# Queries stored by chunk, keys by token tile, and 14 of 36 weight units handled ahead of the projection blocks, in a fused attention and gated feed-forward kernel

## The chip, the cores and the metric

The kernel runs on all 8 cores of one Trainium2 chip. Each core computes 2 of the 16 sequences; the cores exchange nothing. The metric is device time in microseconds (us) of one execution, that of the slowest core. Engine names: PE (TensorE), DVE (VectorE), ACT (ScalarE), POOL (GpSimd), SP (SyncE, which only issues DMAs here). Each engine runs its own list of instructions in order and waits on semaphores.

## The reference

```python
def attn(x, Wqkv, bqkv, Wproj, bproj, gamma):      # x: (16, 2048, 1024) f32
    qkv = x @ Wqkv + bqkv
    q, k, v = jnp.split(qkv, 3, axis=-1)
    attn = jnp.einsum('bqd,bkd->bqk', q, k) / math.sqrt(d)
    attn = attn * mask[None, :, :]     # gamma**(i-j) or 0 inside blocks of 128, else 1
    attn = jax.nn.softmax(attn, axis=-1)
    out = jnp.einsum('bqk,bkd->bqd', attn, v)
    return out @ Wproj + bproj

def ffn(x, w_gate, w_up, w_down):                  # int32 weights, 3072 hidden
    wg, wu, wd = (w.astype(f32) / 127.0 for w in (w_gate, w_up, w_down))
    h = jax.nn.silu(einsum('bsd,hd->bsh', x, wg)) * einsum('bsd,hd->bsh', x, wu)
    return einsum('bsh,dh->bsd', h, wd)

x = x + attn(layernorm(x), ...)
x = x + ffn(layernorm(x), ...)
```

## The kernel before

One core works on 4096 rows of x (2 sequences) in eight blocks `st` of 512 rows (`TA`; four tiles of 128). All large products are computed by a two-by-two block scheme with seven products in place of eight (`NPR = 7`, "positions" `pos`): some operands of a position are a plain block, others a sum or difference of two blocks (the tables `LEFT` and `RIGHT`). Operands are split in a high and a low 16-bit part (`_hi`, `_lo`), and three matmuls take the place of one f32 product (two in the feed-forward).

The stages, in PE's order:

- **Fold.** Wq and Wk are multiplied into one matrix (`m_hi`, `m_lo`), Wv and Wproj into another (`wv_hi`, `wv_lo`), so that scores need x and one product of x, and values leave the attention already projected. The second half has eight groups `d`. Beside it the feed-forward weights are prepared: 36 units `w` of 128 x 2048 int32 values in DRAM. For one unit POOL issues a load with a cast to bf16 (`load_unit`), DVE forms five sums of its quarters (`weight_unit`), and SP stores these to `wgu_scr` or `wd_scr` (`store_w_sums`). The two quarters that a position needs as they are ("raw blocks") are copied from DRAM to DRAM with the cast, by POOL's queue. Units 0 to 14 (`NFOLD = 15`) are handled in the fold stage, in two buffers `fbuf` and a ring of eight buffers `fsum`; the others, three per block, in one buffer `wbuf`. A load on `wbuf` waits until all sums of the unit before it are stored.
- **Projection blocks**, `st` = 0 to 7. PE runs 16 slots of 24 matmuls in each: slots 0 to 7 make queries (`L2053`, 512 columns moving), 8 to 15 values (`L2070`). Behind slots 3, 6, 9 and 12 (`TR_AT`) PE transposes one normalised tile of the next block (`tr_xn(st+1, j)`, `L1857`), which DVE's `norm(st+1, j)` leaves in `xnA`. ACT and DVE split the transposed tile into `xnf_hi` and `xnf_lo` (`split_xn`). POOL forms the sums for keys, queries and values (`k_sums`, `q_sums`, `v_sums`); ACT rounds them, DVE forms the low parts (`sums_lo`, `query_lo`), SP stores them in DRAM (`store_k`, `store_q`, `store_v`; `store_k_direct` stores plain blocks of `xnf`). POOL's `load_unit` and DVE's `weight_unit` stand between these by hand.
- **Attention**, eight blocks `b` of 512 queries. Scores run 28 steps (four key blocks times seven positions); SP loads key tiles in a ring of four and the block's queries `qs_hi`, `qs_lo` per position. Values run seven positions of four tiles `vb` in a ring of five. PE's order is scores 0, scores 1, values 0, scores 2, values 1 and so on; during values of block a SP also loads the first key tiles (position 1) and the queries (from position 2) of block a+2.
- **Feed-forward**, eight blocks of 512 rows, which read `wgu_scr` and `wd_scr`.

SP's list is one hand-written order of all loads and stores, so a store that waits for its data holds back whatever stands behind it; the same holds for a load on POOL and the sums behind it. The lines that matter below: `store_k_direct` L414, `store_q` L438, `store_w_sums` L445, `load_q` L455, SP's fold and block loops L548 to L594, `load_unit` L727, POOL's block loop from L798, DVE's block loop from L1568, `scores` L1921, the query slots L2046 to L2056.

## Time and profile before

| what | value |
|---|---|
| runs shown | 4034.57, 4571.08, 4664.69 us (median 4571.08) |
| the profiled execution | 4027.55 us |
| its span on the slowest core | 4026.0 us (the eight cores: 3993.3 to 4026.0) |
| PE busy | 3886.2 us, 97% |
| DVE, POOL, ACT busy | 2369.8, 1634.2, 1142.5 us |
| DMA queues, share of 16 engines | SP's queue q1 61.9%, POOL's queue q0 5.1% |

The page lists the busy time of each engine, and where an instruction waited, what released it. PE's matmuls overlap, so a busy time of 1.89 us for eight of them goes with a step of 1.73 us to the next eight. The clock of PE stands in tenths of full speed; it is at half speed after some of its waits.

### The profile page before, as it was taken

To read this page: it belongs to the slowest core of one execution; us is meant where nothing else is said; L and a number is where in the kernel's file an instruction comes from. 1 tells how busy PE (TensorE), PEld (TensorE's weight loads), DVE (VectorE), ACT (ScalarE), POOL (GpSimd) and SP (SyncE) were. 2 spreads that over 40 slices of the span, in tenths; PEclk is the share of its full clock that TensorE was granted. 3 is DMA by queue.
4 is the path that set the end of the run, shared out by engine and by line. 5 is a ranking of instruction groups with operands and counts; after the bars stand their busy time and mean duration, and the time that the engine had idled before them with its cause. 6 is when DMAs were issued, how large, how long until landed. Compare 5 with 4: busy or idle time off the path is not lost.

```text
span 4026.0 us, 72998 instructions; the slowest of 8 cores (3993.3 to 4026.0 us)
## 1 busy us (share of the span) xinstructions
PE 3886.2 (97%) x26172; PEld 2567.5 (64%) x26172; DVE 2369.8 (59%) x3054; ACT 1142.5 (28%) x1652; POOL 1634.2 (41%) x1378
## 2 busy tenths in 40 slices
PE   8869999999999999999999999999999999999999
PEld 3424444445767566577574776868586877868585
DVE  4457777774455465465476665647465655656463
ACT  3123333332122022122132332324232333324231
POOL 0135555553154163263264342515152442515152
PEclk9989999999999999999999999999999999999999
DMA  6787777769688788788778755556565655556563
GB/s 175 138 180 175 195 181 201 186 163 207 217 242 249 237 242 249 241 251 256 241 222 246 227 171 178 180 170 193 154 209 155 197 168 182 175 171 188 163 189 116
DMA packets 494343, 792.88 MB, mean 197 GB/s; under 512 B 81315, under 2 KB 224163, under 8 KB 493988
## 3 DMA queue, kind: packets, MB, share of 16 engines
q1 hardware_dynamic: 472676, 738.91, 61.9%
q0 software_dynamic: 15552, 28.32, 5.1%
q10 hardware_dynamic: 5760, 20.97, 1.4%
q8 instruction: 216, 3.54, 0.4%
q14 instruction: 139, 1.14, 0.1%
HBM read 671.11 MB, written 154.68 MB: 205 GB/s over the span
## 4 chain that ended last, share of the span: by engine, by line
PE 72%; DMA 9%; issue 5%; POOL 5%; DVE 4%; SPq 4%; ACT 2%; DVEq 0%; POOLq 0%; ACTq 0%
PE ps L2116 29%; PE ps L2141 14%; PE ps L1999 12%; PE ps L1932 6%; PE ps L2070 3%; DMA vb_lo<-vl_scr 2%; DMA wgu_scr<-fsum 2%; PE ps L1841 2%; SPq L451 2%; PE ps L2053 1%; DMA kb_lo<-kl_scr 1%; POOL psm L830 1%; POOL p_lo L850 1%; POOL psm L832 1%; DMA wbuf<-wffn 1%
## 5 line engine op out<-in xcount | busy, mean ns | idle before, releaser
L2116 PE MATMUL ps<-xf_hi,wgu 128*128 128x256 bf16 x5376 | 1174.2, 273 | 0.0
L2116 PE MATMUL ps<-xf_lo,wgu 128*128 128x256 f16 x5376 | 1174.2, 273 | 0.0
L1747 DVE TENSOR_TENSOR cb<-cb,ps 128x512 f32<-128x512 f32 x768 | 493.2, 682 | 301.1 <-PE ps L2116 300.7
L2116 PEld LDWEIGHTS ps<-xf_hi,wgu 128*128 128x128 bf16 x5376 | 526.0, 98 | 61.8
L2116 PEld LDWEIGHTS ps<-xf_lo,wgu 128*128 128x128 bf16 x5376 | 526.1, 98 | 61.6
L903 POOL TENSOR_TENSOR hsum<-h 128x256 f32<-128x256 f32 x288 | 201.4, 728 | 885.6 <-DVE h L1757 885.6
L1932 PE MATMUL ps<-qs_hi,kb_hi 128*128 128x256 bf16 x1792 | 490.5, 274 | 20.5 <-DMA kb_lo<-kl_scr 14.8
L2141 PE MATMUL ps<-wdb,hf_hi 128*128 128x512 bf16 x1344 | 509.4, 379 | 0.0
L2141 PE MATMUL ps<-wdb,hf_lo 128*128 128x512 bf16 x1344 | 509.4, 379 | 0.0
L1932 PE MATMUL ps<-qs_lo,kb_hi 128*128 128x256 f16 x1792 | 490.5, 274 | 0.0
L1932 PE MATMUL ps<-qs_hi,kb_lo 128*128 128x256 bf16 x1792 | 490.5, 274 | 0.0
L830 POOL TENSOR_TENSOR psm<-ss 128x256 f32<-128x256 f32 x168 | 156.2, 956 | 531.0 <-ACT ss L1058 531.0
L1757 DVE SCALAR_TENSOR_TENSOR h<-cb,sg 128x512 f32<-128x512 f32 x192 | 318.2, 1657 | 83.4 <-ACT sg L1224 83.3
L1999 PE MATMUL ps<-vb_hi,p_hi 128*128 128x512 bf16 x876 | 332.6, 380 | 13.7 <-DMA vb_lo<-vl_scr 13.5
L1999 PE MATMUL ps<-vb_lo,p_hi 128*128 128x512 f16 x876 | 332.7, 380 | 0.0
L1999 PE MATMUL ps<-vb_hi,p_lo 128*128 128x512 bf16 x876 | 332.5, 380 | 0.0
L1771 DVE SCALAR_TENSOR_TENSOR ob<-ps,ob 128x512 f32<-128x512 f32 x192 | 120.0, 684 | 354.4 <-PE ps L2141 354.4
L914 POOL TENSOR_TENSOR hf_lo<-hsum,hf_hi 128x1280 f16<-128x1280 f32 x96 | 252.2, 2627 | 145.3 <-ACT hf_hi L1198 145.3
L1431 DVE TENSOR_TENSOR ss<-ss,ps 128x512 f32<-128x512 f32 x256 | 165.1, 682 | 196.1 <-PE ps L1932 141.6
L1544 DVE SCALAR_TENSOR_TENSOR ob<-ps,inv,ob 128x512 f32<-128x512 f32 x160 | 111.1, 744 | 225.8 <-PE ps L1999 221.4
L2141 PEld LDWEIGHTS ps<-wdb,hf_lo 128*128 128x128 f16 x1344 | 131.5, 98 | 154.8
L2141 PEld LDWEIGHTS ps<-wdb,hf_hi 128*128 128x128 bf16 x1344 | 131.5, 98 | 154.3
(201 smaller groups left out, 5807.4 us busy)
## 6 DMA issues: line engine op xcount, KB each, us to landing
...
wdb<-wd_scr SPq DMA_DIRECT2D x168, 512.0 KB, 3.9
...
xsA<-x SPq DMA_DIRECT2D x32, 512.0 KB, 6.0
x_scr<-ob SPq DMA_DIRECT2D x32, 512.0 KB, 5.4
```

Of the source, the lines that this page charges most:

```text
L830: e.tensor_tensor(dst[:, k, :], blocks[:, b1, :], blocks[:, b2, :], OP.add).then_inc(p_ok, 1)
L903: e.tensor_tensor(hsum_c[:, k, :], h32_c[:, b1, :], h32_c[:, b2, :], op).then_inc(hs_ok, 1)
L914: e.tensor_tensor(hfl_c[:, 2:7, i, :], hsum_c[:, :, :], hfh_c[:, 2:7, i, :], OP.subtract).then_inc(hl_ok, 1)
L1431: e.tensor_tensor(o, o, BANKS[use % NBANK], op).then_inc(sv_ok, 1)
L1747: e.tensor_tensor(cb[:, cs], cb[:, cs], BANKS[bank % NBANK], op).then_inc(gu_v, 1)
L1757: e.scalar_tensor_tensor(h32_c[:, bs, :], cb_c[:, bs, 1, :], 1.0 / (127.0 * XS), sg_c[:, bs, :], OP.mult, OP.mult).then_inc(h_ok, 1)
L1771: e.scalar_tensor_tensor(o, BANKS[b % NBANK], sign / 127.0, o, OP.mult, OP.add).then_inc(o_ok, 1)
L1932: ins = e.matmul(bank[:, m * TH:(m + 1) * TH], k[n % KRING][:, k0:k0 + 128], q[:, q0:q0 + TH], start=(c == 0 and l == 0), stop=(c == DH - ...
L1999: ins = e.matmul(BANKS[(use + j) % NBANK], p[:, pos, i, js], w[:, d0:d0 + 512], start=(i == 0 and l == 0), stop=(i == NK - 1 and l == 2))
L2070: ins = e.matmul(bank, x[:, t:t + 128], w[:, c:c + 512], start=(p == 0 and dc == 0), stop=(p == 2 and dc == DC - 1))
L2116: ins = e.matmul(BANKS[b % NBANK][:, m * TH:(m + 1) * TH], wgu[slot][:, m * 512 + c * 128:m * 512 + (c + 1) * 128], x[:, x0:x0 + TH], star ...
L2141: ins = e.matmul(BANKS[(b + j) % NBANK], hx[:, h0:h0 + 128], wdb[v % DRING][:, (i % 4) * 512:(i % 4 + 1) * 512], start=(i == 0 and l == 0) ...
```

## The change

Four things change.

1. **Layouts in DRAM and SBUF.** `qh_scr`, `ql_scr` become one contiguous array per block and chunk c (four chunks of 128 partitions x 1792), so a store of a chunk has rows of 3584 bytes where it had 896 rows of 512 bytes, and a load fetches a chunk (448 KB) where it fetched a position (256 KB). Only the second block's queries are still loaded by position (`load_second_q`, rows of 512 bytes), since their room comes free by position. Scores wait for all four chunks (`wait_queries`). `xnf_hi`, `xnf_lo` are laid out by token tile, so the plain key blocks are stored in rows of 1 KB and not of 256 bytes; the query slots then read their 512 moving columns as four runs of 128.
2. **Raw blocks from SBUF.** Fold units are 14, and their raw blocks are stored by SP from `fbuf` (`store_w_raw`) instead of copied by POOL; the load of unit w waits also for the raw stores of unit w-2. The other 22 units are dealt out to the blocks as (3, 3, 3, 3, 3, 3, 4, 0) and keep the copies.
3. **Order.** The last fold unit's stores stand behind the first key stores on SP; in each block POOL's first unit load stands behind the second `q_sums`, DVE's first `weight_unit` of the block behind `norm(st+1, 1)` and a part of the next queries, and SP's stores of units ahead of `store_v`.
4. The store of `cq` counts on the semaphore `kd_out`, on which SP's first key loads wait. Queries of blocks 2 to 7 are loaded in value positions 2 and 3 instead of 2 to 5.

```diff
-    qh_scr = nc.dram_tensor("qh_scr", [NST, 128, NPR, DH, TH], BF16, kind="Internal").ap()
+    qh_scr = nc.dram_tensor("qh_scr", [NST, DH, 128, NPR * TH], BF16, kind="Internal").ap()
...
-        xnfh_c = xnf_hi.rearrange("p (x c t) -> p x c t", x=2, c=DC)
+        xnfh_c = xnf_hi.rearrange("p (x j c t) -> p x j c t", x=2, j=NSUB, c=DC)
...
-        FOLD_UNITS = (1, 2, 2, 2, 2, 2, 2, 2)
+        FOLD_UNITS = (1, 2, 2, 2, 2, 2, 2, 1)
+        BLOCK_UNITS = (3, 3, 3, 3, 3, 3, 4, 0)
...
+            def store_w_raw(w):
+                side = LEFT if w < 2 * NP else RIGHT
+                e.wait_ge(wl_in[w % 2], 16 * (w // 2 + 1))
+                for pos in range(NPR):
+                    if isinstance(side[pos], int):
+                        e.dma_start(out=weight_home(w, pos), in_=fbuf[w % 2][:, half(side[pos])]
+                                    ).then_inc(wraw_out[w % 2], 16)
...
-            def load_q(b, pos):
+            def load_q(b, c):
                 if b > 0:
-                    e.wait_ge(sp_mm, NPS * b - NPR + pos + 1)
+                    e.wait_ge(sp_mm, NPS * b)
                 for dst, src in ((qs_hi, qh_scr), (qs_lo, ql_scr)):
-                    e.dma_start(out=dst[:, pos * DH * TH:(pos + 1) * DH * TH].rearrange(
-                                    "p (c t) -> p c t", c=DH),
-                                in_=src[b, :, pos, :, :]).then_inc(q_in[pos], 16)
+                    e.dma_start(out=dst[:, c * NPR * TH:(c + 1) * NPR * TH], in_=src[b, c]
+                                ).then_inc(q_in[c], 16)
...
                 for w in fold_units(d):
-                    store_w_sums(w)
+                    if w < NFOLD - 1:
+                        store_w_raw(w)
+                        store_w_sums(w)
...
                     store_k_direct(0, 1)
+                    store_w_raw(NFOLD - 1)
+                    store_w_sums(NFOLD - 1)
                 else:
+                    store_w_sums(block_units(st - 1)[-1])
                     store_v(st - 1, 1)
-                    store_w_sums(NFOLD + 3 * st - 1)
...
-                    e.wait_ge(kd_out, 128 * NST)
+                    e.wait_ge(kd_out, 128 * NST + 16)
...
                 if more:
+                    store_w_sums(units[1])
                     store_v(st, 0)
-                    store_w_sums(units[1])
...
-                        if 2 <= pos and c % 2 == 0 and b + 1 < NST and 2 * (pos - 2) + c // 2 < NPR:
+                        if pos in (2, 3) and c % 2 == 0 and b + 1 < NST:
                             load_q(b + 1, 2 * (pos - 2) + c // 2)
...
                 elif w < NFOLD:
                     e.wait_ge(wsum_ok, 5 * (w - 1))
+                    e.wait_ge(wraw_out[w % 2], 32 * (w // 2))
...
-                    if isinstance(side[pos], int):
+                    if isinstance(side[pos], int) and w >= NFOLD:
...
                 q_sums(DH * st)
-                if more:
-                    load_unit(units[0])
...
                 q_sums(DH * st + 1)
+                if more:
+                    load_unit(units[0])
                 q_sums(DH * st + 2)
...
-                    weight_unit(units[0])
                     norm(st + 1, 1)
                 query_lo(n + 2, (0, 1))
+                if more:
+                    weight_unit(units[0])
...
-                    e.wait_ge(q_in[pos], 32 * (b + 1))
+                    wait_queries(b, pos)
...
-                                ins = e.matmul(bank, w[:, c:c + 128],
-                                               x[:, xb + dc * TA:xb + (dc + 1) * TA],
+                                ins = e.matmul(bank.rearrange("p (j t) -> p j t", j=NSUB),
+                                               w[:, c:c + 128], x[:, st % 2, :, dc, :],
```

The order shows three places of the move. On POOL, at the start of block 1, the kernel before has these rows (`qtmp` are the sums of queries, `wbuf` the unit's load, `wgu_scr<-wffn` its two raw copies):

```order
L721 TENSOR_SCALAR vareps<-mv 128x4
L724 TENSOR_TENSOR rstd<-vareps,mhalf 128x4
L774 TENSOR_TENSOR qtmp<-qF_69 128x256 x3
L777 TENSOR_TENSOR qtmp<-qF_69 128x512
L738 DMA wbuf<-wffn 128x2048
L742 DMA wgu_scr<-wffn 128x512 x2
L774 TENSOR_TENSOR qtmp<-qF_70 128x256 x3
L777 TENSOR_TENSOR qtmp<-qF_70 128x512
L774 TENSOR_TENSOR qtmp<-qF_69 128x256 x3
L777 TENSOR_TENSOR qtmp<-qF_69 128x512
```

and the changed kernel these:

```order
L743 TENSOR_SCALAR vareps<-mv 128x4
L746 TENSOR_TENSOR rstd<-vareps,mhalf 128x4
L797 TENSOR_TENSOR qtmp<-qF_69 128x256 x3
L800 TENSOR_TENSOR qtmp<-qF_69 128x512
L797 TENSOR_TENSOR qtmp<-qF_70 128x256 x3
L800 TENSOR_TENSOR qtmp<-qF_70 128x512
L761 DMA wbuf<-wffn 128x2048
L765 DMA wgu_scr<-wffn 128x512 x2
L797 TENSOR_TENSOR qtmp<-qF_69 128x256 x3
L800 TENSOR_TENSOR qtmp<-qF_69 128x512
```

The load and its copies moved behind the second group of query sums.

On DVE, in the same block, the kernel before has (`qo_lo` queries, `wsum` and `wbuf` the five sums of a unit, `xnA` and `xsA` the two instructions of `norm`):

```order
L1344 TENSOR_TENSOR qo_lo_85<-qF_70,qo_hi_83 128x256 x2
L1305 TENSOR_TENSOR xnf_lo<-ps,xnf_hi 128x8x128
L1344 TENSOR_TENSOR qo_lo_85<-qtmp,qo_hi_83 128x512
L1344 TENSOR_TENSOR qo_lo_85<-qtmp,qo_hi_83 128x768
L1357 TENSOR_TENSOR wsum_73<-wbuf 128x512
L1357 TENSOR_TENSOR wsum_74<-wbuf 128x512
L1357 TENSOR_TENSOR wsum_75<-wbuf 128x512
L1357 TENSOR_TENSOR wsum_76<-wbuf 128x512
L1357 TENSOR_TENSOR wbuf<-wbuf 128x512
L1292 TENSOR_SCALAR xnA<-xsA,mv,rstd 128x1024
L1297 SCALAR_TENSOR_TENSOR xsA,cq<-xnA,wc_b 128x1024
```

and the changed kernel:

```order
L1373 TENSOR_TENSOR qo_lo_85<-qF_70,qo_hi_83 128x256 x2
L1334 TENSOR_TENSOR xnf_lo<-ps,xnf_hi 128x1024
L1373 TENSOR_TENSOR qo_lo_85<-qtmp,qo_hi_83 128x512
L1373 TENSOR_TENSOR qo_lo_85<-qtmp,qo_hi_83 128x768
L1322 TENSOR_SCALAR xnA<-xsA,mv,rstd 128x1024
L1327 SCALAR_TENSOR_TENSOR xsA,cq<-xnA,wc_b 128x1024
L1373 TENSOR_TENSOR qo_lo_84<-qF_69,qo_hi_82 128x256 x2
L1386 TENSOR_TENSOR wsum_73<-wbuf 128x512
L1386 TENSOR_TENSOR wsum_74<-wbuf 128x512
L1386 TENSOR_TENSOR wsum_75<-wbuf 128x512
L1386 TENSOR_TENSOR wsum_76<-wbuf 128x512
L1386 TENSOR_TENSOR wbuf<-wbuf 128x512
```

The five sums moved behind the norm and behind the first part of the next queries.

On SP, at the end of the fold stage, the kernel before has (`fsum` the stores of unit sums, `kh_scr`, `kl_scr` the key stores of block 0, those from `ko` being the key sums):

```order
L451 DMA wgu_scr<-fsum_96 128x512
L451 DMA wgu_scr<-fsum_97 128x512
L419 DMA kh_scr<-xnf_hi 128x4x128
L419 DMA kl_scr<-xnf_lo 128x4x128
L419 DMA kh_scr<-xnf_hi 128x4x128
L419 DMA kl_scr<-xnf_lo 128x4x128
L426 DMA kh_scr<-ko_hi 128x5x512
L426 DMA kl_scr<-ko_lo 128x5x512
L419 DMA kh_scr<-xnf_hi 128x4x128
L419 DMA kl_scr<-xnf_lo 128x4x128
L419 DMA kh_scr<-xnf_hi 128x4x128
L419 DMA kl_scr<-xnf_lo 128x4x128
```

and the changed kernel:

```order
L460 DMA wgu_scr<-fsum_95 128x512
L422 DMA kh_scr<-xnf_hi 128x512
L422 DMA kl_scr<-xnf_lo 128x512
L422 DMA kh_scr<-xnf_hi 128x512
L422 DMA kl_scr<-xnf_lo 128x512
L428 DMA kh_scr<-ko_hi 128x5x512
L428 DMA kl_scr<-ko_lo 128x5x512
L422 DMA kh_scr<-xnf_hi 128x512
L422 DMA kl_scr<-xnf_lo 128x512
L422 DMA kh_scr<-xnf_hi 128x512
L422 DMA kl_scr<-xnf_lo 128x512
L451 DMA wgu_scr<-fbuf_94 128x512 x2
```

Ahead of the key stores stand now the stores of 13 units where 15 stood, each with a pair of raw stores (`fbuf`) more, and the last unit's stores follow behind the keys. The key rows are 128x512 where they were 128x4x128.

## Rows read from the trace of the kernel before

**Rows 1.** The page: span, then busy us, share and instructions of each engine

```profile
span 4026.0 us, 72998 instructions; the slowest of 8 cores (3993.3 to 4026.0 us)
...
PE 3886.2 (97%) x26172; PEld 2567.5 (64%) x26172; DVE 2369.8 (59%) x3054; ACT 1142.5 (28%) x1652; POOL 1634.2 (41%) x1378
```

**Rows 2.** Waits of PE, 0 to 320 us: line, released by: us, times, longest

```profile
PE ps L1857 <- DVE xnA L1292: 33.6, 3, 20.8
```

**Rows 3.** Timeline of PE, 120 to 330 us: start, us, instruction [idle before, releaser]

```profile
252.28 3.57 PE L2053 MATMUL ps<-xnf_hi,m_hi 128*128 128x512 bf16 x8 [14.90 <-DVE wv_lo L1268]
...
301.88 1.94 PE L1857 MATMUL ps<-ident,xnA 128*128 128x128 f32 x8 [20.81 <-DVE xnA L1292]
```

**Rows 4.** Waits of PE, 320 to 960 us

```profile
PE ps L1857 <- DVE xnA L1292: 31.4, 9, 7.9
```

**Rows 5.** Waits of PE, 1100 to 2200 us

```profile
PE ps L1999 <- DMA vb_lo<-vl_scr: 13.5, 15, 3.2
```

**Rows 6.** Stretches: length, busy us of PE, PEld, DVE, ACT, POOL, clock, DMA, GB/s

```profile
1348.00:1359.00 11.00, 9.18 (x43) 3.69 (x42) 2.73 (x4) 0.00 (x0) 0.00 (x0) 1.00 0.98 302
```

**Rows 7.** DMA, 140 to 250 us: queues, then issues with KB each and us to landing

```profile
q0 software_dynamic: 4968, 9.25, 66.7%
q1 hardware_dynamic: 9130, 9.89, 30.8%
...
wgu_scr<-fsum SPq DMA_DIRECT2D x63, 128.0 KB, 12.5
fbuf<-wffn POOLq DMA_DIRECT2D x12, 512.0 KB, 9.1
wgu_scr<-wffn POOLq DMA_DIRECT2D x24, 128.0 KB, 12.2
```

**Rows 8.** Timeline of SP's queue, 120 to 330 us

```profile
277.75 0.84 SPq L426 DMA_DIRECT2D kl_scr<-ko_lo  x1
```

**Rows 9.** Timeline of ACT, 120 to 330 us

```profile
284.10 1.66 ACT L971 CAST ko_hi<-tmp 128x512 bf16<-128x512 f32 x3 [14.03 <-DMA kl_scr<-ko_lo]
```

**Rows 10.** Timeline of DVE, 120 to 320 us

```profile
255.09 3.40 DVE L1357 TENSOR_TENSOR fsum<-fbuf 128x512 bf16<-128x512 bf16 x5
...
264.30 2.34 DVE L1318 TENSOR_TENSOR ko_lo<-tmp,ko_hi 128x512 f16<-128x512 f32 x2
...
296.48 3.01 DVE L1357 TENSOR_TENSOR wsum<-wbuf 128x512 bf16<-128x512 bf16 x4
...
300.81 0.80 DVE L1292 TENSOR_SCALAR xnA<-xsA,mv,rstd 128x1024 f32<-128x1024 f32 x1
```

**Rows 11.** Timeline of POOL, 362 to 462 us

```profile
386.21 0.63 POOL L738 DMA_DIRECT2D wbuf<-wffn  x1 [12.98 <-DMA wgu_scr<-wbuf]
...
449.66 0.60 POOL L738 DMA_DIRECT2D wbuf<-wffn  x1 [4.24 <-DMA wgu_scr<-wbuf]
```

**Rows 12.** Timeline of PE, 362 to 462 us

```profile
399.30 1.94 PE L1857 MATMUL ps<-ident,xnA 128*128 128x128 f32 x8 [7.93 <-DVE xnA L1292]
...
415.74 1.89 PE L2070 MATMUL ps<-wv_lo,xnf_hi 128*128 128x512 bf16 x8
417.47 1.04 PE L1857 MATMUL ps<-ident,xnA 128*128 128x128 f32 x8
```

**Rows 13.** Timeline of PE, 450 to 700 us: transposes behind slot 3

```profile
471.96 1.06 PE L1857 MATMUL ps<-ident,xnA 128*128 128x128 f32 x8 [0.78 <-DVE xnA L1292]
```

**Rows 14.** Timeline of SP's queue, 860 to 1110 us

```profile
939.86 4.38 SPq L568 DMA_DIRECT2D cq_scr<-cq  x1
```

**Rows 15.** DMA issues of the whole run: queue, KB each, us from issue to landing

```profile
cq_scr<-cq SPq DMA_DIRECT2D x1, 16.0 KB, 22.2
```

**Rows 16.** Timeline of PE, 860 to 1110 us

```profile
863.81 1.94 PE L1857 MATMUL ps<-ident,xnA 128*128 128x128 f32 x8 [4.06 <-DVE xnA L1292]
...
977.79 0.27 PE L1932 MATMUL ps<-qs_hi,kb_hi 128*128 128x256 bf16 x1
...
992.40 0.27 PE L1932 MATMUL ps<-qs_hi,kb_hi 128*128 128x256 bf16 x1 [3.96 <-DMA kb_lo<-kl_scr]
```

78 lines of the change are left out of this document (50 added, 28 removed).

## The prediction

> **What bounds the kernel now.** I read the page first [rows 1]: TensorE (PE) is busy 3886 of 4026 us on the slowest core, so all that a change of DMA rows, queues and order can win is the idle 140 us and the half clock behind it; the matmuls stay the same in number and shape. So I asked the trace next what ended PE's waits, and where. Before 320 us PE waits 33.6 us, in three pieces, for `xnA` (VectorE's normalised rows, which PE transposes) [rows 2], and once 14.9 us for `wv_lo` [rows 3]. From 320 to 960 us it waits nine times, 31.4 us, again for `xnA` [rows 4]. From 1100 to 2200 us it waits 13.5 us for value tiles [rows 5]. No edit touches the feed-forward behind that. The change therefore has three places to act: the fold stage, the projection blocks, and the loads of the attention.
>
> The profiled execution took 4027.55 us around a span of 4026.0, and 4034.57 is the run nearest to it. The median shown, 4571.08, belongs to the two disturbed runs of the three; comparisons leave such runs out, so my sum starts from the profiled one.
>
> **Fold stage, the units.** In 140 to 250 us the 16 DMA engines are nearly full: 66.7% of their time is POOL's queue q0, 30.8% SP's queue q1 [rows 7]. q0's share is 73.4 us of all engines for twelve unit loads and 24 raw copies, 6.1 us per unit. q1 moved 9.89 MB in 33.9 us, 3.4 us per MB, so one sum of 0.131 MB costs 0.45 us and five cost 2.2. A unit costs 8.3 us. The copies wrote 24*128 of 9216 KB of q0, one third, 2.0 us per unit; as stores from SBUF on q1 they cost 2*0.45 = 0.9. So a unit falls to 7.2 us. Up to PE's third query slot eleven units (2 to 12) are worked through: at 1.1 us each, 12 us. That is the lower bound if the queue stays full. The upper one is all of PE's waits ahead of that slot, (33.6 - 20.8) + 14.9 = 27.7 us, and the half clock behind them (eight matmuls in 3.57 us at 252.28 where 1.89 is normal [rows 3, 12], 1.7 us, three times: some 5), 32.7. I take 20: the copies landed later (12.2 us) than loads of four times their size (9.1), so a byte of theirs cost more than the third that I charged. **Gain 20, bounds 12 and 32.7**, unless the new wait eats it (rival 2).
>
> **Fold stage, the key store.** The next wait, 20.8 us at 301.88 [rows 3], has a chain: PE waits for `xnA` (300.81), which stands in VectorE's order behind a weight unit (from 296.48, 4.3 us) [rows 10] and behind key sums that ScalarE could begin only at 284.10, having waited 14.0 us for the key store [rows 9]. SP issued that store at 277.75 [rows 8], after the stores of every fold unit. VectorE had those key sums ready at 266.6, 14.3 us after the third slot began (252.28); 3.4 us of that went to unit 13 (255.09) [rows 10]. In the new order the last unit stands behind both key stores and no unit stands ahead of these sums, so I put the store at 11 + 1 us after the slot, where it was 25.5: 13.5 us earlier. With the weight unit moved behind the norm (4.3) the transposes come 17.8 us earlier of the 20.8; some 3 us of wait are left. **Gain 18, bounds 4.3** (the store no earlier) **and 21.7** (all of the wait, and 1.94 us for the transposes where 1.04 is normal).
>
> **Projection blocks.** Each block waits at the transposes behind slot 6. At 386.21 POOL issues a load that waited 13.0 us for the stores of an earlier unit [rows 11]; the sums of the next queries (`q_sums`) stand behind it, ScalarE and VectorE behind those, `norm(st+1, 1)` behind them and behind a weight unit, and PE begins at 399.30, 7.9 us late [rows 12]. The new POOL order puts that load behind `q_sums(DH*st+1)`, and VectorE's weight unit behind the norm. What is late next? The load is no later, its stores still have to land; the weight unit falls into VectorE's wait for the next query slot, and the norm for slot 9 has three slots of room. A second chain limits the transposes behind slot 3: POOL's load at 449.66 waited 4.2 us [rows 11], and the value sums, statistics and `norm(st+1, 0)` come behind it. Those transposes are on time or 0.8 us late now [rows 13], so without help they would be the next wait. But the diff also issues the stores of `units[1]` ahead of `store_v(st, 0)`, so that load should not wait any more, and the chain gains 3 to 4 us.
>
> How much this is: a slot of 24 matmuls takes 3*1.73 = 5.18 us from start to start; 0.16 us of each 1.89 overlap the next, so eight transposes of 1.04 take 0.88 [rows 12]; 16 slots and four sets are 86.4 us. From 301.88 to 863.81 [rows 3, 16] lie six blocks, 561.9 us, so 43.5 us are lost, waits and half clock together. **Gain 41, bounds 28** (2 to 3 us per block come back at slot 3) **and 43.5**. The wide rows of keys and queries take work from SP and the DMA engines here; PE waits for neither, so I count them as nothing; without the POOL and VectorE moves they would only shorten the 13.0 us wait.
>
> **Start of the scores.** Now scores wait for the seven query positions one by one; afterwards the first waits for all four chunks, 3.67 MB, behind 2.1 MB of keys. In the row at 1348 the full DMA engines move 302 GB/s [rows 6], so 5.8 MB take 19 us from SP's first key load, which now waits for the store of `cq` by name: issued at 939.86, 22.2 us to land [rows 14, 15], 962.1. That gives 981 where PE came at 977.8, a wait of 3 to 4 us, while the present 4.0 us wait at 992.40 [rows 16] should go with the shorter query stores. The second set of queries comes in 512-byte rows and costs a little more. **Loss 3, bounds -4 and 8.**
>
> **Value stage.** Queries of the next block came as seven pairs of 256 KB over value positions 2 to 5; now four pairs of 448 KB come in positions 2 and 3: 3.67 MB there, where 2.1 were. DMA is full there (0.98 at 302 GB/s, and PE loses 1.8 of 11 us [rows 6]), so 1.57 MB more are 5.2 us per block if no ring hides it, over six blocks 31; nothing, if the five value tiles read ahead do. The waits that exist say that the ring has no slack, but the later positions get lighter. **Loss 15, bounds 0 and 31.**
>
> **Sum.** 20 + 18 + 41 - 3 - 15 = 61 us: span 3965, time 3966.5, say 3967.
>
> **A rule against it.** The new load of unit w waits until the raw stores of unit w-2 have landed in DRAM. The row shows landings of 12.5 us for stores of that kind in this stage [rows 7]. The Trainium skill ("DMA: Bandwidth & Descriptors", Anatomy of one DMA) says that most of a DMA's fixed 2 us is the wait for the write's receipt, longest towards HBM; the trace agrees that a store lands long after its 0.45 us of work, but far later than 2 us. By the page alone the sum would lose 2 us for each of eleven units, 22 us; by the row's latency it is rival 2.
>
> **Rivals.**
> 1. *More falls.* The fold stage loses 45 of the 54.4 us of its upper bounds, the blocks 43, and the value ring hides the queries: 88 us, 3939. For it: PE has nothing else to wait for. Against: the full DMA row at 1348.
> 2. *The wait on landed raw stores replaces the copies.* Load (9.1) and store (12.5) follow one another on two buffers, so two units take at least 21.6 us, 10.8 each, against twelve in 110 us, 9.2 each, now [rows 7]. Then the units gain nothing: 61 - 20 = 41 us, 3987. Against: with less on q0 both latencies should shrink.
> 3. *Queries collide fully with values*: 31 instead of 15, 3983.
> 4. *Slower: strided matmuls.* Query matmuls now read four runs of 128 columns that lie 2 KB apart in SBUF instead of one run of 512. No row shows a moving operand like it; the nearest is 8 matmuls of 512 in 1.73 us, 216 ns each [rows 12]. There are 8*8*24 = 1536 of them. At 40 ns more apiece the 61 us are gone, at 93 ns the kernel is 2% slower, and at half rate (332 us more) it takes about 4298. For it: only that it is untried; against: each run is 128 neighbouring elements.
>
> On rival 4 the Trainium skill ("SBUF — State Buffer", Door 1: The DMA port swizzle) says that SBUF is read in lines of 16 bytes and that a step to a new line costs only without two hits in each; a run of 256 bytes is 16 whole lines. By it the price is nothing; no run here shows it.
>
> **How the numbers follow.** My forecast, 3947 to 3983: 0.55. Rival 1: 0.22. Rivals 2 and 3, alone or together (3983 to 4003): 0.17. Rival 4: 0.06. Two per cent, about what a measurement of this kernel can tell from no change, is 3947 here: faster 0.22, same 0.55 + 0.17 = 0.72, slower 0.06. The range of 3938 to 4002 takes in the forecast, half of rival 1 and nearly all of rivals 2 and 3.
>
> **What would show it.** Right: `xnA` waits at PE vanish from 320 to 960 us and blocks follow one another in 86 to 88 us; PE begins its third query slot near 232 and the transposes behind slot 6 of block 0 near 264; scores begin near 899; the `vb_lo` waits grow from 13.5 to some 28 us. Wrong: a query slot longer than 5.2 us (rival 4); unit loads that follow the raw stores' landing within a microsecond or two, some 10 us apart (rival 2); a wait behind slot 3 in each block (the value chain); a wait of more than 8 us for `qs_lo` at the start of the scores.

## The result, and the profile after

Runs of the changed kernel took 3993.13, 3994.71 and 3995.20 us; against the kernel before the ratio is 0.9896, with a 95% interval of 0.9868 to 0.9925. That is some 42 us less (1.04% of 4034.57; the two profiled executions lie 34.4 us apart), inside the range of 3938 to 4002 and "within 2%", but 26 us above the 3967 that were forecast. (Executions in which a die ran at a lower clock are left out of every ratio here; of one kernel below, e_order, only such an execution was profiled, so it is read on a core of the other die.)

The page: span and instructions.

```profile
span 3991.6 us, 72946 instructions; the slowest of 8 cores (3966.7 to 3991.6 us)
```

PE's waits from 0 to 320 us: line, what released it, us in total, times, longest.

```profile
PE ps L1889 <- DVE xnA L1322: 5.8, 2, 4.0
```

The same from 320 to 960 us:

```profile
PE ps L2110 <- DVE vF L1365: 10.7, 7, 8.7
PE ps L1972 <- DMA qs_lo<-ql_scr: 6.1, 1, 6.1
```

The same from 1100 to 2200 us:

```profile
PE ps L2039 <- DMA vb_lo<-vl_scr: 27.6, 21, 2.7
```

Before the blocks 5.8 us of waits for `xnA` are left of 33.6 [rows 2]. In the blocks no wait for `xnA` is left where there were nine [rows 4]; a wait of 8.7 us for `vF` (the values that VectorE takes out of PSUM) and one for `qs_lo` come in, and the waits for value tiles doubled [rows 5]. PE's timeline from 120 to 330 us, at the places that the prediction named (start, us, instruction, and in brackets the idle time before it):

```profile
208.57 1.89 PE L2093 MATMUL ps<-xnf_hi,m_hi 128*128 128x512 bf16 x8
210.30 1.89 PE L2093 MATMUL ps<-xnf_lo,m_hi 128*128 128x512 f16 x8
...
232.11 3.49 PE L2093 MATMUL ps<-xnf_hi,m_hi 128*128 128x512 bf16 x8 [13.02 <-DVE wv_lo L1298]
...
264.65 1.94 PE L1889 MATMUL ps<-ident,xnA 128*128 128x128 f32 x8 [4.00 <-DVE xnA L1322]
...
293.64 3.44 PE L2110 MATMUL ps<-wv_hi,xnf_hi 128*128 128x512 bf16 x8 [3.18 <-DVE vF L1365]
```

The same at the end of block 6:

```profile
793.57 1.04 PE L1889 MATMUL ps<-ident,xnA 128*128 128x128 f32 x8
```

The same in block 7 and at the first score:

```profile
903.92 3.57 PE L2110 MATMUL ps<-wv_hi,xnf_hi 128*128 128x512 bf16 x8 [8.70 <-DVE vF L1365]
...
922.40 0.37 PE L1972 MATMUL ps<-qs_hi,kb_hi 128*128 128x256 bf16 x1 [6.05 <-DMA qs_lo<-ql_scr]
```

These are the first query matmuls (their moving operand now four runs of 128), the third query slot, the transposes behind slot 6 of block 0, a value slot of block 0, the transposes behind slot 6 of block 6, a value slot of block 7, and the first score. Set against [rows 3, 16] they split the difference of the two profiled spans, 4026.0 - 3991.6 = 34.4 us, completely:

| stretch on PE | before | after | gain | forecast |
|---|---|---|---|---|
| start to the third query slot | 252.28 | 232.11 | 20.2 | 20 |
| on to the transposes behind slot 6, block 0 | 49.60 | 32.54 | 17.1 | 18 |
| six blocks | 561.93 | 528.92 | 33.0 | 41 |
| on to the first score | 113.98 | 128.83 | -14.9 | -3 |
| on to the end | 3048.2 | 3069.2 | -21.0 | -15 |

The slowest core is core 6 before and core 1 after. With the median of the eight cores for each stretch the gains are 17.9, 17.6, 27.1, -15.1 and -22.6 us: the picture is the same, but part of the 33.0 is a difference between cores (six blocks took 550.2 to 562.2 us before, 525.6 to 531.2 after). The first two places were named to within a microsecond (232 and 264). What failed is the lower half of the table, and, as the runs show, the reason given for the third line.

### The profile page after: what moved, and what is told of

It reads as the page before. It is cut to its first block, busy times and chain, and to the rows that moved or that the text cites. A ratio compares the mean times of both kernels' runs of the same rounds, so it can differ in the third digit from the quotient of the medians.

```text
span 3991.6 us, 72946 instructions; the slowest of 8 cores (3966.7 to 3991.6 us)
## 1 busy us (share of the span) xinstructions
PE 3879.6 (97%) x26172; PEld 2563.1 (64%) x26172; DVE 2380.8 (60%) x3054; ACT 1142.1 (29%) x1652; POOL 1624.0 (41%) x1350
## 4 chain that ended last, share of the span: by engine, by line
PE 75%; DMA 7%; POOL 6%; issue 5%; ACT 3%; DVE 2%; SPq 2%; DVEq 0%; POOLq 0%; ACTq 0%
PE ps L2156 29%; PE ps L2181 15%; PE ps L2039 11%; PE ps L1972 6%; PE ps L2093 6%; PE ps L2110 4%; DMA vb_lo<-vl_scr 3%; PE ps L1873 2%; POOL psm L858 2%; POOL p_lo L878 1%; POOL psm L860 1%; DMA fbuf<-wffn 1%; DMA cq_scr<-cq 1%; PE ps L1903 1%; PE ps L2009 1%
## 5 line engine op out<-in xcount | busy, mean ns | idle before, releaser
L2039 PE MATMUL ps<-vb_hi,p_hi 128*128 128x512 bf16 x876 | 333.7, 381 | 28.3 <-DMA vb_lo<-vl_scr 27.6
```

The lines of the kernel that those rows point to most:

```text
L2039: ins = e.matmul(BANKS[(use + j) % NBANK], p[:, pos, i, js], w[:, d0:d0 + 512], start=(i == 0 and l == 0), stop=(i == NK - 1 and l == 2))
```

## The experiments

Each edits the changed kernel. The runs come from several chips, on which the fastest time of the kernel before lies between 4023.91 and 4040.85 us, more apart than some terms of the sum; so single runs are read by their stages, and by the kernel before on the same chip.

### What carries the blocks

**e_order**: POOL's and VectorE's moves undone.

```diff
                 q_sums(DH * st)
+                if more:
+                    load_unit(units[0])
...
                 q_sums(DH * st + 1)
-                if more:
-                    load_unit(units[0])
...
+                    weight_unit(units[0])
                     norm(st + 1, 1)
                 query_lo(n + 2, (0, 1))
-                if more:
-                    weight_unit(units[0])
```

> The changed kernel with one part undone: POOL's first unit load of a block again behind the first q_sums, VectorE's first weight unit again ahead of norm(st+1, 1). Theory (the prediction): these two moves carry the blocks' gain, so nine or so waits for xnA come back and blocks lie 92 to 97 us apart, not 86.8: 30 to 41 us longer. Rival: the wide rows of keys and queries had shortened the wait for the stores of an earlier unit (13.0 us) by themselves; then less than 12 us longer.

PE's waits from 320 to 880 us (core 0):

```profile
PE ps L2109 <- DVE vF L1365: 2.4, 6, 0.5
```

PE's timeline, the third query slot and the transposes behind slot 6 of block 0:

```profile
233.16 3.57 PE L2092 MATMUL ps<-xnf_hi,m_hi 128*128 128x512 bf16 x8 [10.14 <-DVE wv_lo L1298]
...
273.27 1.94 PE L1888 MATMUL ps<-ident,xnA 128*128 128x128 f32 x8 [10.70 <-DVE xnA L1322]
```

The transposes behind slot 6 of block 6:

```profile
797.59 1.04 PE L1888 MATMUL ps<-ident,xnA 128*128 128x128 f32 x8
```

No wait for `xnA` comes back: six blocks take 524.3 us (273.27 to 797.59). The moves are worth something in block 0 alone: from the third slot to the transposes 40.1 us pass where the changed kernel has 32.5, of which the later blocks give 4.6 back, 3.0 us in all. So the theory fell (the fastest execution took 4008.70 us, the kernel before 4024.15 at least on that chip). Nor was it the wide rows of the queries, by **e_oq**, which also lays the queries out as before (512-byte rows; the diff of the query half of e_lay, below).

> The changed kernel with the query layout undone and the old places of POOL's first unit load and VectorE's first weight unit; the keys keep their wide rows. Theory: it is the query stores (896 rows of 512 bytes twice per chunk) that kept the unit stores back; POOL's first load of a block waits 5 to 13 us again, xnA waits come back, blocks take 91 to 95 us, 25 to 45 us in all. Rival: the keys' 256-byte rows were the burden; then blocks stay within 1 us of 86.8.

It took 3974.10 us; PE waited in its blocks for `vF` alone (2.0 us), and six of them took 526.2 us. **e_lay** then undoes both layouts and keeps all orders.

```diff
-    qh_scr = nc.dram_tensor("qh_scr", [NST, DH, 128, NPR * TH], BF16, kind="Internal").ap()
+    qh_scr = nc.dram_tensor("qh_scr", [NST, 128, NPR, DH, TH], BF16, kind="Internal").ap()
...
-        xnfh_c = xnf_hi.rearrange("p (x j c t) -> p x j c t", x=2, j=NSUB, c=DC)
+        xnfh_c = xnf_hi.rearrange("p (x c t) -> p x c t", x=2, c=DC)
...
-                                ins = e.matmul(bank.rearrange("p (j t) -> p j t", j=NSUB),
-                                               w[:, c:c + 128], x[:, st % 2, :, dc, :],
+                                ins = e.matmul(bank, w[:, c:c + 128], x[:, st % 2, dc, :],
...
-                        if pos in (2, 3) and c % 2 == 0 and b + 1 < NST:
-                            load_q(b + 1, 2 * (pos - 2) + c // 2)
+                        if 2 <= pos and c % 2 == 0 and b + 1 < NST and 2 * (pos - 2) + c // 2 < NPR:
+                            load_q(b + 1, 2 * (pos - 2) + c // 2)
```

> The changed kernel with both layouts undone (queries by position in rows of 512 bytes, plain keys in rows of 256, the query slots reading one run of 512 columns, the loads of queries as before); the orders on POOL, VectorE and SP stay the changed ones. The undone POOL and VectorE moves cost nothing (blocks of 87 us, no wait of POOL's loads), so either the layouts carry the blocks, or each suffices. Theory 1 (the prediction): the new orders suffice alone; blocks stay at 86 to 88 us and the scores begin within 5 us of the changed kernel's. Theory 2: only the wide rows carry it; POOL's loads wait again and blocks take 90 us and more, 20 to 40 us in all. On the strided reads: if they cost anything, eight query matmuls take less than the 1.73 us from start to start that the changed kernel shows.

e_lay, PE's waits from 320 to 880 us:

```profile
PE ps L2105 <- DVE vF L1361: 2.0, 6, 0.5
```

The same from 1100 to 2200 us:

```profile
PE ps L2035 <- DMA vb_lo<-vl_scr: 11.2, 13, 2.5
```

The blocks stay free of `xnA` waits, and the kernel came out lower than the changed one: 3965.48 and 3965.55 us, ratio 0.9847 (0.9818 to 0.9875; the intervals touch). The layouts, with the places of the query loads that go with them, are a loss of some 20 us by the two ratios, and none of it lies in the blocks. It lies behind them: from the first score on, the median core takes 3039.6 us and not 3060.3, and PE's waits for value tiles are 11.2 us, not 27.6. Most of that is the places of the loads and not the layout, since e_q (below) gets 15 of the 20 us with the layout kept. As for the strided reads: eight query matmuls with four runs of 128 take 1.73 us from start to start (208.57 to 210.30), eight with one run of 512 take 1.72 here (345.55 to 347.27), so they cost nothing. What was left for the blocks was SP's order. **e_sp** undoes that alone, **e_spo** with POOL's and VectorE's moves too.

```diff
-                    store_w_sums(block_units(st - 1)[-1])
                     store_v(st - 1, 1)
+                    store_w_sums(block_units(st - 1)[-1])
...
-                    store_w_sums(units[1])
                     store_v(st, 0)
+                    store_w_sums(units[1])
```

> The changed kernel with only SP's order in the blocks undone: the stores of units[1] again behind store_v(st, 0), those of a block's last unit again behind store_v(st-1, 1). Blocks kept their 87 us when the layouts, or the POOL and VectorE moves, or the query layout together with these moves were undone. Theory 1 (the prediction): the POOL and VectorE moves suffice alone; POOL's loads wait again for a unit's stores (up to 13 us), but PE does not, and blocks stay within 1 us of 87. Theory 2: SP's order is what frees the load; xnA waits come back and blocks take 90 to 95 us, 20 to 45 us in all.

> The changed kernel with SP's order, POOL's and VectorE's moves in the blocks undone together; both layouts stay wide. Theory: these orders together are what carried the blocks, each side sufficient alone; POOL's load ahead of q_sums waits 8 to 13 us for stores behind store_v, blocks take 91 to 95 us, 25 to 45 us in all. Rival: the wide rows are a third cover; then blocks stay at 87 us.

e_spo, PE's waits from 320 to 960 us:

```profile
PE ps L1888 <- DVE xnA L1322: 30.1, 7, 7.2
```

SP's queue at the start of block 1:

```profile
342.93 0.56 SPq L437 DMA_DIRECT2D vl_scr<-vo_lo  x1
343.59 5.22 SPq L460 DMA_DIRECT2D wgu_scr<-wsum  x4
348.90 0.45 SPq L460 DMA_DIRECT2D wgu_scr<-wbuf  x1
```

POOL, the block's first unit load:

```profile
354.46 0.63 POOL L761 DMA_DIRECT2D wbuf<-wffn  x1 [10.88 <-DMA wgu_scr<-wbuf]
```

PE, the transposes behind slot 6 of block 0:

```profile
272.98 1.94 PE L1888 MATMUL ps<-ident,xnA 128*128 128x128 f32 x8 [13.06 <-DVE xnA L1322]
```

PE, those of block 6:

```profile
833.60 1.94 PE L1888 MATMUL ps<-ident,xnA 128*128 128x128 f32 x8 [4.04 <-DVE xnA L1322]
```

VectorE there, the last sum of that unit and the value sums behind it:

```profile
338.63 0.41 DVE L1386 TENSOR_TENSOR wbuf<-wbuf 128x512 bf16<-128x512 bf16 x1
338.97 3.48 DVE L1347 TENSOR_TENSOR vo_lo<-tmp,vo_hi 128x512 f16<-128x512 f32 x3
```

The same unit in e_order (core 0), which differs from this in SP's order alone, on SP's queue:

```profile
336.99 2.00 SPq L460 DMA_DIRECT2D wgu_scr<-wsum  x4
```

And on POOL:

```profile
342.74 0.72 POOL L761 DMA_DIRECT2D wbuf<-wffn  x1
```

This is the state before the change again: the stores of a unit (343.59, 348.90) stand behind the value store (342.93), which waits for VectorE's last value sums. The unit was ready at 339.04, so 4.6 us go by before its first store; SP then needs 5.8 us to issue the five, behind the value store, and they land 5.1 us later. POOL's load waits 10.9 us for them, and `q_sums` behind it. In e_order the five are issued in 2.5 us from 336.99 on, and the load waits for nothing. `xnA` waits are back at 30.1 us [rows 4], and six blocks take 560.6 us, as before (561.9). The run took 4040.93 us, where the kernel before took 4040.85 to 4056.00 on that chip; but that the whole is the same is chance, for the transposes behind slot 6 of block 0 still come 28.9 us earlier (272.98 for 301.88), and the start of the scores takes 144.5 us for 114.0. e_sp, PE's waits from 320 to 960 us:

```profile
PE ps L2110 <- DVE vF L1365: 29.4, 10, 10.8
```

PE, the transposes behind slot 6 of block 0:

```profile
268.29 1.07 PE L1889 MATMUL ps<-ident,xnA 128*128 128x128 f32 x8 [4.08 <-DVE xnA L1322]
```

Those of block 6:

```profile
806.52 1.04 PE L1889 MATMUL ps<-ident,xnA 128*128 128x128 f32 x8
```

Six blocks take 538.2 us, and the run took 4010.51. Both theories of e_sp fell short: POOL's first load waits 3.9 us (357.31), waits come back on PE, but for `vF` and not for `xnA`. So SP's two lines alone bring the 560.6 to 524.3, POOL's and VectorE's moves alone to 538.2, both together to 528.9, and the rows nothing (560.6 for 561.9). Which of the two lines does it was not run, nor SP's order with old rows and old orders elsewhere. SP's lines also count further on: the start of the scores takes 140.4 us in e_sp (806.52 to 946.89) where the changed kernel has 128.8.

### The fold stage

**e_raw** copies the raw blocks of the fold units from DRAM to DRAM again; **e_last** puts the last unit's stores ahead of the keys again.

```diff
                     if w < NFOLD - 1:
-                        store_w_raw(w)
                         store_w_sums(w)
...
-                    if isinstance(side[pos], int) and w >= NFOLD:
+                    if isinstance(side[pos], int):
```

```diff
-                    if w < NFOLD - 1:
-                        store_w_raw(w)
-                        store_w_sums(w)
+                    store_w_raw(w)
+                    store_w_sums(w)
...
-                    store_w_raw(NFOLD - 1)
-                    store_w_sums(NFOLD - 1)
```

> The changed kernel with one part undone: the raw blocks of the 14 fold units copied from DRAM to DRAM by POOL's queue again, no raw stores on SP and no wait for them. Theory (the prediction): a unit costs 9.2 us again where it costs 8.0, and PE's third query slot begins at 246 to 252 instead of 232: 14 to 20 us longer, all of it seen at the end. Rival: the gain of 20 us ahead of that slot came from elsewhere (one unit fewer, key stores), since the new wait for landed raw stores takes back what the copies cost; then within 4 us.

> The changed kernel with one part undone: the stores of the last fold unit again ahead of the first key stores on SP. Theory (the prediction): the key store then waits for VectorE's sums of that unit, is issued some 10 us later, and the transposes behind slot 6 of block 0 begin 8 to 13 us later against the third slot (32.5 us behind it now, 49.6 before). Rival: with VectorE's weight unit already behind the key sums the stores of one unit cost SP 3 us; then 0 to 4 us later.

PE's timeline in e_raw, the third query slot:

```profile
250.87 3.43 PE L2086 MATMUL ps<-xnf_hi,m_hi 128*128 128x512 bf16 x8 [12.03 <-DVE wv_lo L1291]
```

PE's timeline in e_last, the third query slot and the transposes behind slot 6 of block 0:

```profile
235.55 3.57 PE L2090 MATMUL ps<-xnf_hi,m_hi 128*128 128x512 bf16 x8 [10.82 <-DVE wv_lo L1295]
...
274.89 1.94 PE L1886 MATMUL ps<-ident,xnA 128*128 128x128 f32 x8 [10.24 <-DVE xnA L1319]
```

With copies the third slot begins at 250.87 instead of 232.11: 18.8 of the 20.2 us gained are the raw stores. e_raw took 4011.09 us, 16 to 18 more than the changed kernel. The last unit's place is worth 6.8 us (274.89 - 235.55 = 39.3 against 32.5), short of the 8 to 13 expected and above the rival's 4; with the 7.6 us of the moves in block 0 (e_order) that makes 14.4 of the 17.1, if the two add. The run took 4027.70 us, where the kernel before took 4040.85 at least; more was lost in it than this, since its slowest core waited 41.2 us for value tiles. Only cores 0 and 1 show that (3089.3 and 3090.7 us behind the first score; the other six 3057.3 to 3063.0, as in the changed kernel), and nothing in the edit explains it.

### The start of the scores

In the changed kernel ScalarE waits twice in block 7 (its timeline):

```profile
885.73 0.71 ACT L1030 CAST qo_hi<-qF 128x256 bf16<-128x256 f32 x2 [10.44 <-DMA ql_scr<-qo_lo]
...
901.91 0.71 ACT L1030 CAST qo_hi<-qF 128x256 bf16<-128x256 f32 x2 [13.05 <-DMA ql_scr<-qo_lo]
```

SP's queue there:

```profile
865.15 1.22 SPq L588 DMA_DIRECT2D cq_scr<-cq  x1
872.59 15.06 SPq L443 DMA_DIRECT2D qh_scr<-qo_hi  x1
...
898.99 0.32 SPq L485 DMA_DIRECT2D kb_hi<-kh_scr  x1
```

The DMA issue of `cq`, KB and us to landing:

```profile
cq_scr<-cq SPq DMA_DIRECT2D x1, 16.0 KB, 33.7
```

The stretch from 880 to 890 us; the last two columns are the share of the 16 DMA engines and GB/s:

```profile
880.00:890.00 10.00, 10.00 (x48) 4.56 (x47) 2.41 (x4) 3.12 (x6) 0.53 (x1) 1.00 1.73 16
```

From 880 to 890 us the busy share of the engines reads 1.73, and they move 16 GB/s, while the 4096 elements of 4 bytes of `cq` are on their way. Its store lands after 33.7 us, where it had taken 22.2 [rows 15]; the query stores around it land late, ScalarE waits 10.4 and 13.1 us for room, VectorE behind it, PE 8.7 us for `vF` (903.92). The key loads begin when `cq` has landed (898.99), and PE waits 6.1 us for queries. **e_cq** cuts that store into eight.

```diff
+                gs = slice(NSUB * st, NSUB * (st + 1))
+                e.wait_ge(cq_ok, 5 * (st + 1))
+                e.dma_start(out=cq_scr.rearrange("(g p) -> p g", p=128)[:, gs], in_=cq[:, gs],
+                            allow_slow_non_contiguous=True).then_inc(row_in, 16)
```

> The changed kernel, with the store of cq cut into eight pieces of 128x4, one per projection block, on a semaphore of its own; the first key loads don't wait for it by name. Theory: the one store of 4096 elements of 4 bytes (issued 865.15, landed 898.88) holds SP's queue, so the query stores of block 7 land 14 to 28 us after their issue, ScalarE waits 10.4 and 13.1 us for them, PE 8.7 us for vF, and the key loads begin only at 898.99. Then all of that goes: scores begin some 113 us behind the transposes behind slot 6 of block 6 (128.8 now), no wait for qs_lo, and the time falls by 14 to 18 us. Rival: the queue is slow there for another reason (vl_scr, issued ahead of cq, took 13.7 us too); then the waits stay, the pieces cost some 3 us in each block, and the time is the same or up to 20 us longer.

e_cq, 553 to 586 us around one piece on the slowest core: DMA share in 40 slices (9 is full), GB/s, and the median landing of the x tiles issued behind it.

```profile
DMA  9999991095989999699649996649189899999999
GB/s 349 349 338 326 139 83 4 9 48 26 65 57 52 35 52 84 109 243 94 15 10 15 25 35 15 25 30 65 15 114 184 228 305 306 238 205 218 264 266 298
...
xsA<-x SPq DMA_DIRECT2D x2, 512.0 KB, 22.2
```

It came out 0.5% slower than the kernel before: ratio 1.0053 (1.0003 to 1.0103). A piece of 512 elements (2 KB) holds the queue about as long as the whole did: x tiles land after 22.2 us (7.4 at the same place of the changed kernel's block, 518 to 551 us), with the engines nearly full at mostly 4 to 114 GB/s. On the slowest core the later blocks take 96.1 to 99.9 us where they took 86.8 to 87.1, so a piece costs PE 9 to 13 us, eight of them several times what the whole store had cost. The theory (fewer elements at a time) fell; of the rival, the price of some 3 us in each block did. **e_cqT** and **e_cqT2** change the row instead: PE transposes `cq`, and 32 rows of 512 bytes are stored. e_cqT2, which differs from e_cqT in where VectorE finishes `cq` (at the start of block 7) and in the slot (3 for 2):

```diff
-                    e.wait_ge(cq_ok, NG + 1)
-                    e.dma_start(out=cq_scr.rearrange("(g p) -> p g", p=128), in_=cq[:, :],
-                                allow_slow_non_contiguous=True).then_inc(kd_out, 16)
+                    e.wait_ge(cq_ok, NG + 2)
+                    e.dma_start(out=cq_scr.rearrange("(g p) -> g p", p=128),
+                                in_=xnA[0:NG, 0:128]).then_inc(kd_out, 16)
...
+                    e.wait_ge(xn_tr, NG + 1)
+                    e.tensor_copy(xnA[0:NG, 0:128], ps2[0:NG, 0:128]).then_inc(cq_ok, 1)
...
+                    if st == NST - 1 and sl == 3:
+                        e.wait_ge(cq_ok, NG + 1)
+                        e.transpose(ps2[0:NG, 0:128], cq[:, :], ident[:]).then_inc(xn_tr, 1)
```

> The changed kernel; ahead of its store cq is transposed by PE (one matmul in block 7) and copied by VectorE, so that the store has 32 rows of 512 bytes where it had 4096 elements of 4 bytes; place and waits stay. Theory: what holds the queue for some 22 us is the 4-byte writes, however many (512 of them in a block cost 7.5 us of PE each time). Then the query stores of block 7 land within 5 us, PE's 8.3 to 8.7 us wait for vF and the 6 us wait for qs_lo go, scores begin some 113 us behind the transposes behind slot 6 of block 6 (now 128.8), and the time falls by 14 to 18 us. Rival: the queue is slow there from the key and query loads of the other cores, which all arrive at the same place of the program; then less than 5 us.

> The changed kernel with cq transposed ahead of its store (32 rows of 512 bytes), VectorE's addition to cq at the start of block 7 and PE's transpose in slot 3, so that PE does not wait for it; nothing else. Theory: of the 14.8 us that the start of the scores lost against the kernel before, the 4-byte store is the cause of nearly all: no wait for vF above 1 us in block 7, no wait for qs_lo, scores 112 to 114 us behind the transposes behind slot 6 of block 6; 12 to 18 us less than the changed kernel. Rival: the waits for whole chunks of queries is a cause of its own; then the qs_lo wait of 4 to 6 us stays and the gain is 8 to 11 us.

e_cqT2, PE's waits for `vF` from 320 to 960 us:

```profile
PE ps L2119 <- DVE vF L1365: 1.9, 6, 0.5
```

e_cqT2, the issue of its store:

```profile
cq_scr<-xnA SPq DMA_DIRECT2D x1, 16.0 KB, 6.1
```

e_cqT2, the stretch from 880 to 890 us:

```profile
880.00:890.00 10.00, 10.00 (x48) 4.57 (x47) 3.75 (x6) 3.54 (x7) 3.68 (x4) 1.00 0.68 205
```

e_cqT2, PE's transposes behind slot 6 of block 6:

```profile
792.45 1.04 PE L1895 MATMUL ps<-ident,xnA 128*128 128x128 f32 x8
```

And its first score:

```profile
907.55 0.37 PE L1978 MATMUL ps<-qs_hi,kb_hi 128*128 128x256 bf16 x1 [2.99 <-DMA qs_lo<-ql_scr]
```

The 8.7 us wait for `vF` is gone, the store lands in 6.1 us, and in the same ten microseconds the engines move 205 GB/s at a share of 0.68. The scores begin 115.1 us behind the transposes (128.8 in the changed kernel, 114.0 before), so 13.7 of the 14.9 us lost there were the 4-byte store; 3.0 us of the query wait stay. That these are the wait for whole chunks is shown by e_best3 (below), which has the same `cq` store and queries by position: there no core waits for queries, and the scores begin 112.0 us behind the transposes on all eight. In time: ratio 0.9868 (0.9824 to 0.9912), 0.28% or 11 us below the changed kernel's, less than the 12 that the theory asked for at least and within the rival's 8 to 11; as the two intervals overlap, it is the stage rows that decide. e_cqT itself showed 0.9942 (0.9908 to 0.9975): PE waited 8.0 us in block 7 for `cq`, which VectorE finished behind a weight unit, so my edit paid back much of what it won. That does not account for all of it: its slowest cores, 0 and 1, took 3083.6 and 3075.4 us behind the first score, the other six 3048.6 to 3059.5, which the edit does not explain.

### The value stage

**e_q** loads one chunk in each of four positions.

```diff
-                        if pos in (2, 3) and c % 2 == 0 and b + 1 < NST:
-                            load_q(b + 1, 2 * (pos - 2) + c // 2)
+                        if pos in (2, 3, 4, 5) and c == 0 and b + 1 < NST:
+                            load_q(b + 1, pos - 2)
```

> The changed kernel, with the queries of the next block loaded one chunk in each of the value positions 2, 3, 4 and 5 instead of two in positions 2 and 3. Theory: the waits for vb_lo grew from 13.5 to 27.6 us because 3.67 MB of queries share two positions with the value tiles while positions 4 to 6 have DMA shares of 0.80 to 0.17; spread, the waits fall back to some 13 us and the time falls by 14 to 17 us. Rival: the four key tiles in position 1 had emptied the ring already; then the waits stay above 22 us and the time falls by less than 5 us.

Its waits for value tiles from 1100 to 2200 us:

```profile
PE ps L2039 <- DMA vb_lo<-vl_scr: 19.4, 17, 2.7
```

They fell from 27.6 to 19.4 us on the slowest core, between theory and rival; the ratio, 0.9859 (0.9819 to 0.9899), is 15 us below the changed kernel's, as the theory had it (the intervals overlap). With queries by position in four positions (e_lay) they are 11.2. **e_best** adds the transposed `cq` (as in e_cqT) and spreads the key tiles; **e_best2** and **e_best3** take the query layout of before and the `cq` of e_cqT2, with key tiles spread and not.

```diff
-                        if pos == 1 and b + 1 < NST:
-                            load_k(NPS * (b + 1) + c)
+                        if pos in (1, 2, 3, 4) and c == 2 and b + 1 < NST:
+                            load_k(NPS * (b + 1) + pos - 1)
```

> The changed kernel with cq transposed ahead of its store, the next block's queries loaded one chunk in each of the value positions 2 to 5, and its first key tiles one in each of positions 1 to 4 instead of four in position 1. Theory: the two gains add up (15 from cq, 15 from the queries as measured), and spreading the keys takes most of the 19 us of vb_lo waits that are left: 3950 to 3957 us where the changed kernel is at 3994. Rival: DMA has no time to spare in the value stage as a whole; then the vb_lo waits stay at 15 to 20 us and the time is 3960 to 3966.

> The changed kernel with its query layout undone (rows of 512 bytes, loaded by position in value positions 2 to 5), cq transposed ahead of its store as before but with VectorE's addition to cq moved to the start of block 7 and PE's transpose to slot 3, so that PE does not wait 8 us for it, and the key tiles spread over value positions 1 to 4. Theory: blocks 87 us, no wait for cq, vF or qs_lo at the start of the scores, vb_lo waits at or below the 11 us of the kernel with both layouts undone: 3938 to 3950 us. Rival: what is won at the start of the scores is given back, since the values start earlier against the same loads; then 3955 to 3966.

> As e_best2, with the four key tiles of the next block again in value position 1. Theory: spreading the keys delayed the value tiles of positions 2 to 4 behind queries and keys (vb_lo waits 25 to 28 us); back in position 1 the waits are 11 to 14 us as in the kernel with both layouts undone, and the start of the scores keeps its 112 us: 3950 to 3958 us. Rival: values that start 8 to 10 us earlier meet the same loads and give half of it back: 3959 to 3966.

e_best: runs of 3958.87 to 3970.52 us (mean 3964), ratio 0.9835 (0.9807 to 0.9864), the lowest ratio here and just clear of the changed kernel's interval, though it keeps the 8 us wait of e_cqT; its waits for value tiles are 14.3 us. By its times that is the rival's 3960 to 3966, not the theory. e_best2 came to 0.9847 (0.9782 to 0.9912), 3977.12 us at best, above both its theory and its rival, with waits for value tiles of 25.1 us on its slowest core. e_best3, with keys in position 1 again, has 14.9 on its own, so spreading the keys does not help with this layout; it came to 0.9853 (0.9802 to 0.9904), 3962.50 at best, not the 3950 to 3958 forecast, and its other executions lie above the rival's 3966 too. Its cores differ, and one stretch shows in what (length, busy PE, PEld, DVE, ACT, POOL, granted clock, DMA share, GB/s). Core 6, the slowest:

```profile
1050.00:1200.00 150.00, 150.00 (x812) 88.24 (x811) 66.73 (x86) 20.17 (x23) 53.67 (x38) 0.81 0.74 206
```

Core 6 is busy all the time at a granted clock of 0.81, core 1 has 1.00 in the same stretch, and the two spans are 3985.0 and 3926.2 us. Ahead of it PE on core 6 waits 5.1 us for a key tile (until 1040.02), has 1.00 again from 1045 to 1050, and 0.81 from 1055 on without a gap; core 2 waits 4.8 us for a key tile (until 1056.56) and keeps 0.99. So the wait alone does not decide it; why two cores of a run lose clock there stays open, and with it whether e_best3 beats e_best.

## Why the prediction was right and wrong

- **Fold units, 20: right, and for its reason.** 20.2 us, 18.8 of them the raw stores (e_raw). Rival 2 did not come: raw stores landed in 4.8 us and loads in 8.6, where 12.5 and 9.1 stood [rows 7], though some of POOL's waits are now put down to them. The DMA issues from 140 to 230 us (KB each, us to landing):

```profile
fbuf<-wffn POOLq DMA_DIRECT2D x11, 512.0 KB, 8.6
wgu_scr<-fbuf SPq DMA_DIRECT2D x24, 128.0 KB, 4.8
```

POOL's timeline, the first and the last of twelve unit loads:

```profile
138.18 0.60 POOL L761 DMA_DIRECT2D fbuf<-wffn  x1 [0.70 <-DVE fsum L1386]
...
225.96 0.53 POOL L761 DMA_DIRECT2D fbuf<-wffn  x1 [10.78 <-DMA wgu_scr<-fbuf]
```

From 138.18 to 225.96 eleven units take 7.98 us each (9.24 before, 7.2 forecast). What the new wait itself costs, no run separates: the same sum that gave 7.2 gave 8.3 where 9.24 was measured, so it was 0.9 us short without that wait already. The Trainium skill ("DMA: Bandwidth & Descriptors", Anatomy of one DMA) has a fixed cost of about 2 us for a DMA that POOL issues; here the raw stores, which SP issues, land after 4.8 us, and at 2 us for each unit on the path 22 us would have gone, where 20.2 were gained.
- **Key store, 18: right in the sum, less so in its parts.** 17.1 us; the forecast had 13.5 of it from the earlier store and 4.3 from the weight unit behind the norm, the runs show 6.8 for the last unit's place (e_last) and 7.6 for POOL's and VectorE's moves (e_order), and 2.7 that neither has. SP issued the store 11.2 us after the slot, where 12 were forecast (its timeline):

```profile
243.29 0.52 SPq L428 DMA_DIRECT2D kl_scr<-ko_lo  x1
```

- **Blocks, 41: the sum nearly, the cause wrong.** Five of the six steps take 86.8 to 87.1 us, as worked out (86.4), but the first takes 94.5. Of the 7.7 us that it has more, 2.4 are half clock behind the 4.0 us wait left at slot 6 (264.65), 3.8 are waits for `vF` and 1.6 half clock behind these (293.64). I had taken the loss of that block as gone with the wait at slot 6; in e_order, without POOL's and VectorE's moves, the same step takes 89.3, so the moves shift a part of the loss from ahead of slot 6 to behind it. The step that failed is "the new POOL order puts that load behind `q_sums`" as the reason for the gain: by itself it brings six blocks to 538.2 us, and SP's two lines by themselves to 524.3. The 13.0 us wait [rows 11] was for stores that stood behind `store_v` on SP. I had used one of these two lines, for the second chain at slot 3, and the other not at all. Asked of SP's timeline, what the load waited for would have been seen: stores whose data are ready, behind one that waits for its own and is then ahead of them in the queue.
- **Wide rows, 0: right for the blocks, and rival 4 did not come** (1.73 us per eight matmuls with four runs of 128, as with one of 512).
- **Start of the scores, -3: wrong, -14.9.** This step failed by its mechanism. The prediction had "5.8 MB take 19 us from SP's first key load", behind a store of `cq` that lands after 22.2 us as before. Two terms were wrong. I took the landing as a price of its own; it was 33.7. And I counted only the key loads behind it, not the query stores in the same queue, on which ScalarE, VectorE and so PE depend: PE lost 8.7 us for `vF` and 6.1 for queries, and 13.7 of the 14.9 came back when the store had wide rows (e_cqT2). The rows to see it in were there. The store took 22.2 us for 16 KB [rows 15], and ScalarE waited for query stores beside it in the kernel before too, for 7.0 and 8.4 us (the second on its timeline), which cost PE only 0.8 us then:

```profile
965.42 0.71 ACT L1000 CAST qo_hi<-qF 128x256 bf16<-128x256 f32 x2 [8.38 <-DMA ql_scr<-qo_lo]
```

  Why it cost more in the changed kernel, no run takes apart; e_lay, with the old layouts and the 4-byte store, has 125.7 us there, e_sp 140.4. The 4.0 us wait for a key tile that was to go with the shorter query stores stayed as well (4.0 at 953.04). The 899 named for the first score had left out the 3 us of its own sum. The Trainium skill ("DMA: Bandwidth & Descriptors", Specifications) wants 512 bytes at least for line rate and says that below it the DMA reads, modifies and writes; the runs agree that 4-byte rows are slow, and show by how much: 16 GB/s, and x tiles held to 22.2 us behind 2 KB. No run shows the reading.
- **Value stage, -15: right in what it names, too small by 6.** Waits for value tiles grew by 14.1 us (13.5 to 27.6), and 28 were named. The stretch lost 21.0. In all of it PE is idle for 60.2 us where it was 46.9, so 13.3 are waits; the other 7.7 are a longer busy time for the same matmuls, which the prediction had not priced. PE runs them at half clock behind its waits, as the first scores show behind the `qs_lo` wait (0.37 us at 922.40 for 0.27 [rows 16]).

Sum: 8 us of the missing 26.6 are block 0, 11.9 the start of the scores, 6 the rest of the attention, 0.7 the fold stage. The time fell outside the 3947 to 3983 of my own sum, in the stretch that I had given to rivals 2 and 3. Neither of them is the reason (the raw stores paid, and the queries cost 21.0 with their clock, not 31), so that the range held it is luck.
